# A graph network's two layers on one core: seven lots with the clearing on ScalarE's queue, h added by TensorE, zeroes by ScalarE, and six early chunks of the node pass

## The chip, the cores and the metric

One core of a Trainium2 chip runs the kernel. The metric is the device time of one execution in microseconds. PE is TensorE (PEld its weight loads), DVE is VectorE, ACT is ScalarE, POOL is GpSimd, SP is SyncE, which here only issues transfers. A name with q (SPq) is that engine's instruction queue.

## What is computed

There are 3125 nodes with 128 features, and 53125 edges, sorted by dst.

```python
h = jnp.maximum(_layernorm(x, axis=-1), 0.0)
# first layer: side[src] += edge_weight * h[dst]
x = x + (h + 3 * side) / 4
h = jnp.maximum(_layernorm(x, axis=-1), 0.0)
# second layer, per dst: softmax over its edges, for each feature
m = h[src] + edge_attr
a = exp(m - max(m)) / sum(exp(m - max(m)))
agg = sum(m * a)
x = x + relu(agg @ mlp_w.T + mlp_b) * scale + h
```

## The kernel before, in words

**Tiling.** Nodes lie in 25 blocks of 125 (NBLK, NP_), worked in seven chunks of four blocks, the last of one (CHUNKS). Edges lie in 104 groups of 512 (G, GROUP), four lanes of 128. A group's dst nodes all fall in a window of 64 rows of h.

**First layer, groups.** The groups are taken in a mixed order (ORDER) in 13 classes of eight. For each step n, SP loads the window of h (hwin, L535, eight slots), DVE marks which row each edge uses (L1266, after PE spreads the numbers in L945), PE multiplies (L989, into ps_b), ACT scales by the edge weights into msg (L759, eight slots), and POOL scatters four times 128 rows into a table in memory, sorted_table (L674), at places that DVE and PE work out every fourth step (L896 to L918, L1202 to L1233). ACT's step n waits until group n - 8 has been scattered.

**First layer, lots.** The table has a section for each lot, a run of classes. LOTS gives for each: classes, partitions, rows per partition and block, and the least number of rows that are surely written. The rest is cleared beforehand from a tile of zeroes (clear_lot, L493, on SP's queue: lot 0 at the start, the others at steps 2, 12, 16 and 20). POOL waits for a lot's clearing before its first scatter into it. When a lot's groups are scattered, its rows are read back in units (load_unit, L514, SP; six ring slots), DVE builds a 0/1 matrix for each row (pick_unit, L1235), PE sums by it (sum_unit, L920, L938), and DVE adds the chunk's sum, times 0.75, to x (add_side, L1250). SPANS says at which steps of the groups a lot's units run (16 to 24, 56 to 84, 88 to 108, 108 to 114); the last lot's seven units come after all groups, and POOL builds three of its matrices (L678 to L687). Loads run four steps ahead (AHEAD). At step 6 DVE adds 0.25 h to x over all blocks (L1306), at step 10 it clears the accumulator of the second layer (L1310, 128 x 6378).

**Start.** Norm statistics by chunk (L1145 to L1166), h by ACT and, for the last block of each chunk, by POOL (norm_last, L655); SP writes h to a table, each chunk in two transfers of 112 and 13 partitions (L503). DVE then works out the block numbers (L1188 to L1200). SP's first window waits for all these writes (L533).

**Second layer.** After the last lot, h is made again and written (L564), and POOL gathers rows of it for each group (L695, four slots; each waits for the sum of the group four before, L1421). DVE, ACT and PE then run a pipeline of five steps' depth over groups. It ends in the node pass: nine chunks of three blocks, the last of one (OUTS). For the first EARLY = 4 of them the logarithm and exponential (L834, L838, at once for all 1500 columns), the aggregates on DVE (L1428, L1431, L1435), the product with mlp_w (L1059) and relu (L829) lie between the last groups (early(t), at odd or even t); their last product (L1069) and the add on DVE (finish, L1443) and everything for the other five chunks come after the groups. There POOL does one of DVE's multiplications (L703).

**Names the change and the prediction touch:** LOTS, SPANS, EARLY (L51, L109, L123); clear_lot; the writes of h; norm_last; count_blocks and find_places (semaphores merged only); sum_unit, add_side, w_t (L1279); the order of PE's work ahead of step 0 (L948 to L959); SP's preload of edge attributes (L552).

Of the kernel before, what the change touches and what calls it, by code (L numbers as in the profile page):

```python
# [50 lines left out]
LOTS = ((1, 114, 2, 100), (5, 120, 8, 672), (4, 112, 7, 528), (2, 112, 4, 224), (1, 114, 2, 100))  # L51
# [3 lines left out]
CLEARERS = 32  # L55
ROUND = 1.5 * 2 ** 23
# [6 lines left out]
def gnn_kernel(nc, x, src, dst, edge_attr, edge_weight, mlp_w, mlp_b, scale, out):  # L63
# [45 lines left out]
    SPANS = ((16, 24), (56, 84), (88, 108), (108, 114))  # L109
# [13 lines left out]
    EARLY = 4  # L123
# [26 lines left out]
    with ExitStack() as ctx:  # L150
# [66 lines left out]
        minus = sb("minus", [P, P])  # L217
        tally = sb("tally", [BN, len(LOTS)])
# [63 lines left out]
        window_cols = sem("window_cols")  # L282
        eps_ready = sem("eps_ready")
# [9 lines left out]
        xh_done = sem("xh_done")  # L293
        h_written = sem("h_written")
        src_real = sem("src_real")
# [25 lines left out]
        own_done = sem("own_done")  # L321
        run_done = sem("run_done")
        based = sem("based")
        base_done = sem("base_done")
# [21 lines left out]
        minus_ready = sem("minus_ready")  # L346
# [38 lines left out]
        side_summed = sem("side_summed")  # L385
# [8 lines left out]
        agg_again = sem("agg_again")  # L394
# [84 lines left out]
        def _(sp):  # L479
# [13 lines left out]
            def clear_lot(q):  # L493
                sp.dma_start(spare_places(q), zeros[0:CLEARERS, 0:CLEAR_ROWS[q] * ROW]
                             .rearrange("p (a c) -> p a c", a=1).to_broadcast([CLEARERS, NBLK, CLEAR_ROWS[q] * ROW])) \
                  .then_inc(cleared[q], 16)

            clear_lot(0)
            CLEAR_STEPS = (2, 12, 16, 20)
# [26 lines left out]
            for n in range(STEPS + AHEAD):  # L526
                if n < G:
# [4 lines left out]
                    if n == 0:  # L532
                        sp.wait_ge(h_written, 32 * NCH)  # L533
# [3 lines left out]
                if n in CLEAR_STEPS:  # L537
                    clear_lot(1 + CLEAR_STEPS.index(n))
# [13 lines left out]
                if n in range(3 * SLOTS, 4 * SLOTS):  # L552
                    if n == 3 * SLOTS:
# [3 lines left out]
                    k = n - 3 * SLOTS  # L557
# [56 lines left out]
        def _(pool):  # L614
            nc.gpsimd.memset(prev_g[:, :], -1).then_inc(lists_set, 1)
# [518 lines left out]
        def _(dve):  # L1134
# [149 lines left out]
            for n in range(STEPS):  # L1284
# [46 lines left out]
                for u in units_at(n + 1):  # L1331
                    pick_unit(u)
# [282 lines left out]
```

## Time and profile before

| | us |
|---|---|
| median of 3 runs (lowest, highest) | 1181.49 (1180.3, 1184.05) |
| the profiled execution's own time | 1183.9 |
| its span in the trace | 1182.1 |
| POOL busy | 838.6 (71%) |
| PE busy | 925.1 (78%) |
| DVE busy | 730.5 (62%) |
| ACT busy | 565.3 (48%) |
| mean granted clock of TensorE | 0.847 of full speed |

Times in the rows below are from the span's start; the execution has 1.8 us more around the span. In a timeline, a row gives start and duration in us, the engine, the line, the operation, the tile written and read, the count that is merged into it, and in brackets how long the engine was idle before it and what ended that idling. "Issue" there means that nothing the profile shows was waited for.

### The profile page before, as it was taken

To read this page: it belongs to the slowest core of one execution; us is meant where nothing else is said; L and a number is where in the kernel's file an instruction comes from. 1 tells how busy PE (TensorE), PEld (TensorE's weight loads), DVE (VectorE), ACT (ScalarE), POOL (GpSimd) and SP (SyncE) were. 2 spreads that over 40 slices of the span, in tenths; PEclk is the share of its full clock that TensorE was granted. 3 is DMA by queue.
4 is the path that set the end of the run, shared out by engine and by line. 5 is a ranking of instruction groups with operands and counts; after the bars stand their busy time and mean duration, and the time that the engine had idled before them with its cause. 6 is when DMAs were issued, how large, how long until landed. Compare 5 with 4: busy or idle time off the path is not lost.

```text
span 1182.1 us, 19309 instructions
## 1 busy us (share of the span) xinstructions
PE 925.1 (78%) x5311; PEld 760.2 (64%) x5311; DVE 730.5 (62%) x1109; ACT 565.3 (48%) x1760; POOL 838.6 (71%) x902
## 2 busy tenths in 40 slices
PE   2576999975899995997736778777787877788885
PEld 1454876653788884887734666666666666667664
DVE  7263544422365553466465777788777877777884
ACT  3222233222122222121044777777777777778874
POOL 5487777777777777777447777777777777777741
PEclk9999955555587876699876999999999999998988
DMA  7798531111665625568433333333333433333312
GB/s 197 177 203 210 171 92 62 61 63 59 175 162 136 182 78 150 152 195 237 138 97 77 105 102 107 105 107 104 107 106 105 107 106 104 104 103 102 90 36 56
DMA packets 83738, 142.70 MB, mean 121 GB/s; under 512 B 18941, under 2 KB 44067, under 8 KB 83671
## 3 DMA queue, kind: packets, MB, share of 16 engines
q1 hardware_dynamic: 56231, 85.78, 27.9%
q0 software_dynamic: 26624, 55.43, 16.0%
q10 hardware_dynamic: 816, 0.70, 0.2%
q8 instruction: 29, 0.48, 0.2%
q14 instruction: 38, 0.31, 0.1%
HBM read 95.38 MB, written 46.46 MB: 120 GB/s over the span
## 4 chain that ended last, share of the span: by engine, by line
POOL 46%; PE 26%; issue 17%; DMA 5%; DVE 3%; ACT 2%; SPq 0%; ACTq 0%; POOLq 0%; DVEq 0%
POOL msg L695 32%; POOL sorted_table L674 13%; PE ps_sum L938 12%; PE ps_b L989 7%; DMA ring<-sorted_table 3%; PE ps_cap L916 2%; PE ps_mt L945 2%; DMA sorted_table<-msg,place_t 1%; ACT hs L723 1%; POOL bank L685 1%; PE ps_sum L1040 1%; DVE bank L1266 1%; DVE bank L1244 1%; DMA xs<-in_x_dram 0%; DMA msg<-h_table,rows 0%
## 5 line engine op out<-in xcount | busy, mean ns | idle before, releaser
L674 POOL DMA_INDIRECT sorted_table<-msg,place_t x416 | 407.5, 980 | 147.8 <-issue 122.6
L695 POOL DMA_INDIRECT msg<-h_table,rows x416 | 396.3, 953 | 138.1 <-issue 125.9
L759 ACT ACTIVATE msg<-ps_b,w_t 128x128 f32<-128x128 f32 x416 | 118.4, 367 | 269.9 <-PE ps_b L989 269.9
L1040 PEld LDWEIGHTS ps_sum<-bank 128*128 128x128 f32 x1664 | 208.1, 196 | 55.9 <-issue 51.4
L938 PE MATMUL ps_sum<-ring,bank 112*125 112x128 f32 (+2 forms) x1150 | 181.1, 326 | 53.9 <-DVE bank L1244 35.3
L989 PE MATMUL ps_b<-hwin,bank 64*128 64x128 f32 x832 | 181.4, 383 | 45.5 <-DVE bank L1266 17.1
L938 PEld LDWEIGHTS ps_sum<-ring,bank 112*125 112x125 f32 (+2 forms) x1150 | 170.8, 235 | 62.3 <-issue 49.1
L1040 PE MATMUL ps_sum<-bank 128*128 128x64 f32 x1664 | 202.4, 276 | 1.6 <-DVE bank L1405 1.6
L1266 DVE TENSOR_SCALAR bank<-ps_mt,part_col 64x512 f32<-64x512 f32 x104 | 77.2, 742 | 202.2 <-PE ps_mt L945 202.2
L989 PEld LDWEIGHTS ps_b<-hwin,bank 64*128 64x128 f32 x832 | 154.9, 276 | 68.1 <-DVE bank L1266 32.0
L1398 DVE TENSOR_TENSOR_SCAN bank<-ps_cap,bank 128x511 f32<-128x511 f32 x104 | 133.1, 1280 | 3.7
L1421 DVE TENSOR_TENSOR m<-m,msg 128x512 f32<-128x512 f32 x104 | 72.4, 696 | 100.6 <-DMA msg<-h_table,rows 100.6
L1394 DVE TENSOR_TENSOR_SCAN bank<-ps_cap,bank 128x512 f32<-128x512 f32 x104 | 132.6, 1275 | 2.0 <-ACT bank L775 1.6
L1018 PE MATMUL ps_cap<-cap_g,identb 104*128 104x512 bf16 x104 | 42.3, 407 | 100.4 <-DVE bank L1398 100.4
L1244 DVE TENSOR_TENSOR bank<-ps_mt,ring 112x875 f32<-112x875 f32 (+4 forms) x74 | 82.0, 1117 | 62.6 <-DMA ring<-sorted_table 43.4
L1028 PE MATMUL ps_b<-m,minus 128*128 128x512 f32 x208 | 114.3, 633 | 0.0
L782 ACT ACTIVATE far<-iota_w,rel_minus 128x64 f32<-128x64 f32 x416 | 110.6, 341 | 0.0
L775 ACT COPY bank<-ps_mt 128x512 f32<-128x512 f32 x104 | 61.0, 587 | 63.3 <-PE ps_mt L1050 63.2
L1018 PEld LDWEIGHTS ps_cap<-cap_g,identb 104*128 (+1 forms) x104 | 10.2, 98 | 122.1 <-issue 101.5
L1050 PE MATMUL ps_mt<-ident,m 128*128 128x128 f32 x416 | 65.5, 282 | 18.0 <-DVE m L1421 18.0
L753 ACT COPY msg<-low_t 128x4 f32<-128x4 f32 x104 | 21.6, 208 | 112.2 <-DMA sorted_table<-msg,place_t 112.2
L1405 DVE TENSOR_TENSOR bank<-m,ps_b 128x512 f32<-128x512 f32 x104 | 69.2, 666 | 8.9 <-ACT ps_b L822 8.5
(153 smaller groups left out, 1027.4 us busy)
## 6 DMA issues: line engine op xcount, KB each, us to landing
m<-in_edge_attr_dram SPq DMA_DIRECT2D x103, 256.0 KB
ring<-sorted_table SPq DMA_DIRECT2D x25, 495.0 KB
ring<-sorted_table SPq DMA_DIRECT2D x25, 404.2 KB
sorted_table<-msg,place_t POOLq DMA_INDIRECT x416
msg<-h_table,rows POOLq DMA_INDIRECT x416
ring<-sorted_table SPq DMA_DIRECT2D x12, 470.2 KB
ring<-sorted_table SPq DMA_DIRECT2D x12, 462.0 KB
sorted_table<-m SPq DMA_DIRECT2D x1, 3712.5 KB, 23.1
```

The costliest lines, as they stand in the source:

```text
L674: nc.gpsimd.indirect_dma_start(sorted_table[:, :], bass.IndirectOffsetOnAxis(ap=place_t[:, n, j:j + 1], axis=0), msg[:, s, j, :], None).th ...
L695: nc.gpsimd.indirect_dma_start(gathered[:, g % LANDING, j, :], None, h2_table[:, :], bass.IndirectOffsetOnAxis(ap=rows[:, g, j:j + 1], axi ...
L759: copied = nc.scalar.activation(msg[:, s, j, 0:D], ps_b[:, b, j, :], ACT.Copy, scale=w_t[:, g, j:j + 1])
L782: nc.scalar.activation(far[:, j, :], iota_w[:, :], ACT.Abs, bias=rel_minus[:, bass.ds(g, 1), j:j + 1].rearrange("p a j -> p (a j)")) \
L938: mm = pe.matmul(ps_sum[0:NP_, k % 2, at:at + D], picks[0:of, t, i * wide + r, :], ring[0:of, u % RING, i * wide + r, 0:D], start=(r == 0) ...
L989: mm = pe.matmul(ps_b[:, b, j, :], here[:, b, j, :], hwin[:, s, :], start=True, stop=True)
L1028: pe.matmul(ps_b[:, b, :, :].rearrange("p j c -> p (j c)"), minus[:, :], m[:, (k - 2) % SLOTS, :, :].rearrange("p j c -> p (j c)"), start= ...
L1040: mm = pe.matmul(ps_sum[:, b, q * WINDOW:(q + 1) * WINDOW], ec[:, b, q, j, :], oh[:, b, j, :], start=(j == 0), stop=(j == LANES - 1))
L1244: nc.vector.tensor_tensor(picks[0:of, u % PICKS, 0:wide, :], nodes[0:of, :].rearrange("p (a n) -> p a n", a=1) .to_broadcast([of, wide, NP_]),
L1266: nc.vector.tensor_scalar(here[:, n % 2, :, :], ps_mt[0:WINDOW, 0, :].rearrange("p (e j) -> p j e", j=LANES), part_col[0:WINDOW, 0:1], Non ...
L1394: nc.vector.tensor_tensor_scan(now, ps_cap[:, 0, :], mt[:, b, :], before, ALU.min, ALU.max).then_inc(scan_done, 1)
L1398: nc.vector.tensor_tensor_scan(back, ps_cap[:, 0, GROUP - 1:0:-1], back, mx[:, c, GROUP - 1:GROUP], ALU.min, ALU.max) \
```

## The change

It does the following. (1) LOTS becomes seven lots, SPANS six spans that end at step 111. (2) clear_lot moves to ACT's queue: lot 0 before the norm, the others after ACT's steps 2, 8, 12, 16, 20 and 24. (3) SP writes only the 112 partitions of h; POOL writes the other 13 (write_short), one chunk behind norm_last. (4) The 0.25 h is added by PE into the sums of lot 0 with a scaled identity; the 0.75 goes into the edge weights, so that add_side is a plain add. (5) ACT clears the accumulator by eight copies at steps 32 to 39. (6) part_col and the block numbers are made earlier, sum_base(0) before the second transposes, the near numbers later. (7) In a step DVE adds a chunk's sum before it picks the next unit. (8) EARLY is 6. (9) SP preloads edge attributes at steps 40 to 47. Some semaphores are merged, which changes no order.

```diff
-LOTS = ((1, 114, 2, 100), (5, 120, 8, 672), (4, 112, 7, 528), (2, 112, 4, 224), (1, 114, 2, 100))
+LOTS = ((1, 114, 2, 100), (2, 112, 4, 224), (3, 120, 5, 376), (3, 120, 5, 376), (2, 112, 4, 224), (1, 114, 2, 100),
+        (1, 114, 2, 100))
+ZERO_CUTS = 8
-    SPANS = ((16, 24), (56, 84), (88, 108), (108, 114))
+    SPANS = ((16, 28), (32, 52), (56, 78), (80, 96), (96, 107), (107, 111))
-    EARLY = 4
+    EARLY = 6
...
             for c, ch in enumerate(CHUNKS):
                 sp.wait_ge(h_done, ch[-1] - c)
                 sp.wait_ge(h_last, c + 1)
-                for p0, p1 in PARTS:
-                    sp.dma_start(blocks(h_table[0:N, :])[p0:p1, ch[0]:ch[-1] + 1, :],
-                                 hs[p0:p1, ch[0]:ch[-1] + 1, :]).then_inc(h_written, 16)
+                sp.dma_start(blocks(h_table[0:N, :])[0:WIDE, ch[0]:ch[-1] + 1, :],
+                             hs[0:WIDE, ch[0]:ch[-1] + 1, :]).then_inc(h_written, 16)
...
-                        sp.wait_ge(h_written, 32 * NCH)
+                        sp.wait_ge(h_written, 16 * NCH)
+                        sp.wait_ge(short_written, 16 * NCH)
...
-                if n in CLEAR_STEPS:
-                    clear_lot(1 + CLEAR_STEPS.index(n))
...
-                if n in range(3 * SLOTS, 4 * SLOTS):
+                if n in range(5 * SLOTS, 6 * SLOTS):
...
+            def write_short(c, ch):
+
+                pool.wait_ge(h_done, ch[-1] - c)
+                pool.wait_ge(h_last, c + 1)
+                nc.gpsimd.dma_start(blocks(h_table[0:N, :])[WIDE:NP_, ch[0]:ch[-1] + 1, :],
+                                    hs[WIDE:NP_, ch[0]:ch[-1] + 1, :]).then_inc(short_written, 16)
+
             for c, ch in enumerate(CHUNKS):
                 norm_last(c, ch, shift_done, h_raw, h_last)
+                if c >= 1:
+                    write_short(c - 1, CHUNKS[c - 1])
+            write_short(NCH - 1, CHUNKS[-1])
...
+            CLEAR_STEPS = (2, 8, 12, 16, 20, 24)
+            act.wait_ge(zeroed, 1)
+            clear_lot(0)
             normalize(0, h_done, 1)
...
                 copied.then_inc(msg_ready, 1)
+                if n in CLEAR_STEPS:
+                    clear_lot(1 + CLEAR_STEPS.index(n))
+                if n in range(32, 32 + ZERO_CUTS):
+                    n0, n1 = COLS * (n - 32) // ZERO_CUTS, COLS * (n - 31) // ZERO_CUTS
+                    nc.scalar.copy(acc_t[:, :, n0:n1], zero_col[:, 0:1].rearrange("p (a c) -> p a c", a=1)
+                                   .to_broadcast([P, 2, n1 - n0])).then_inc(acc_zero, 1)
...
+                    if q == 0:
+                        pe.matmul(ps_sum[0:NP_, k % 2, at:at + D], quarter[0:NP_, 0:NP_], hs[:, a, :],
+                                  start=True, stop=False)
...
+            pe.wait_ge(marks_made, 5 + 2 * BATCH)
+            pe.wait_ge(blocks_told, 3)
+            pe.wait_ge(base_ready, 1)
+            spread_blocks(0)
             pe.wait_ge(near_done, 1)
             spread_near(0)
-            pe.wait_ge(marks_made, 5 + 2 * BATCH)
-            pe.wait_ge(blocks_told, 3)
-            spread_blocks(0)
             pe.wait_ge(lists_loaded, 16 * 9)
             turn_list(w_g, ps_sum[:, 0, :])
+            sum_base(0)
             pe.wait_ge(low_done, 1)
             turn_list(low_f, ps_sum[:, 1, :])
-            pe.wait_ge(base_ready, 1)
-            sum_base(0)
             sum_places(0)
...
                 norm_stats(0, ch)
+                if c == 0:
+                    block_numbers()
...
-            nc.vector.tensor_copy(w_t[:, :, :], turned(ps_sum[:, 0, :])).then_inc(lists_ready, 1)
+            nc.vector.tensor_scalar(w_t[:, :, :], turned(ps_sum[:, 0, :]), 0.75, None, ALU.mult).then_inc(lists_ready, 1)
...
-                if n == 6:
-
-                    dve.wait_ge(h_done, NBLK - NCH)
-                    dve.wait_ge(h_last, NCH)
-                    nc.vector.scalar_tensor_tensor(out=xs[0:NP_, :, :], in0=hs[:, :, :], scalar=0.25,
-                                                   in1=xs[0:NP_, :, :], op0=ALU.mult, op1=ALU.add).then_inc(xh_done, 1)
-                    dve.wait_ge(xh_done, 1)
                 if n == 10:
-                    nc.vector.memset(acc_t[:, :, :], 0.0).then_inc(acc_zero, 1)
...
-                for u in units_at(n + 1):
-                    pick_unit(u)
                 for q in range(LAST):
                     for c in range(NCH):
                         if chunk_end(q, c) + 1 == n:
                             add_side(q, c)
+                for u in units_at(n + 1):
+                    pick_unit(u)
```

## Rows read from the trace of the kernel before

**Rows 1.** The page: the span, and the chain that ended last, by engine.
```profile
span 1182.1 us, 19309 instructions
...
POOL 46%; PE 26%; issue 17%; DMA 5%; DVE 3%; ACT 2%; SPq 0%; ACTq 0%; POOLq 0%; DVEq 0%
```

**Rows 2.** Lines L674, L695: count, ns least/median/most, first and last start.
```profile
L674 POOL DMA_INDIRECT sorted_table<-msg,place_t x416: 954/958/6381, 32.2 to 573.6; - x139
...
L695 POOL DMA_INDIRECT msg<-h_table,rows x416: 940/944/1837, 616.6 to 1138.4; - x139
```

**Rows 3.** Timelines of POOL and of DVE, 47 to 90 us.
```profile
55.85 0.96 POOL L674 DMA_INDIRECT sorted_table<-msg,place_t  x1 [8.51 <-ACT msg L759]
...
64.42 3.49 DVE L1306 SCALAR_TENSOR_TENSOR xs<-hs,xs 125x3200 f32<-125x3200 f32 x1
...
64.68 4.06 POOL L674 DMA_INDIRECT sorted_table<-msg,place_t  x1 [0.30 <-issue]
...
81.67 6.38 POOL L674 DMA_INDIRECT sorted_table<-msg,place_t  x1 [0.30 <-issue]
...
81.78 5.37 DVE L1310 MEMSET bank<- 128x6378 f32 x1 [1.28 <-issue]
```

**Rows 4.** Timeline of all engines, 28 to 53 us.
```profile
28.36 0.58 SPq L494 DMA_DIRECT2D sorted_table<-m  x1
...
29.69 11.13 SPq L535 DMA_DIRECT2D hwin<-h_table  x5
...
52.33 1.78 PEld L989 LDWEIGHTS ps_b<-hwin,bank 64*128 64x128 f32 x8 [12.89 <-issue]
```

**Rows 5.** Timeline of all engines, 18 to 29 us.
```profile
18.43 0.76 POOL L662 TENSOR_SCALAR hs<-hs 125x128 f32<-125x128 f32 x1
...
25.30 3.02 SPq L535 DMA_DIRECT2D hwin<-h_table  x3
...
28.69 2.07 PE L989 MATMUL ps_b<-hwin,bank 64*128 64x128 f32 x8
```

**Rows 6.** Stretch: its us, busy us (count) PE, PEld, DVE, ACT, POOL; clock, DMA share, GB/s.
```profile
300.00:540.00 240.00, 225.81 (x1262) 196.53 (x1262) 122.81 (x172) 59.89 (x241) 182.05 (x191) 0.75 0.56 153
```

**Rows 7.** The chain in order of time, 290 to 390 us: start, us, what.
```profile
299.36 3.75 PE ps_sum L938 x16
303.10 2.00 PE ps_b L989 x8
...
324.46 2.00 PE ps_b L989 x8
...
369.69 1.85 PE ps_sum L938 x16
371.55 1.08 PE ps_b L989 x8
...
387.48 1.08 PE ps_b L989 x8
```

**Rows 8.** Timeline of POOL, 590 to 605 us.
```profile
592.61 4.62 POOL L685 TENSOR_SCALAR bank<-iota_n,ring 114x125 f32<-114x125 f32 x8 [1.94 <-DMA ring<-sorted_table]
600.29 4.62 POOL L685 TENSOR_SCALAR bank<-iota_n,ring 114x125 f32<-114x125 f32 x8 [3.06 <-DMA ring<-sorted_table]
```

**Rows 9.** Timelines of DVE and POOL, 1080 to 1082 us.
```profile
1080.54 0.54 DVE L1428 TENSOR_TENSOR bank<-bank,ring 128x375 f32<-128x375 f32 x1
...
1080.64 1.26 POOL L695 DMA_INDIRECT msg<-h_table,rows  x1 [0.30 <-issue]
```

**Rows 10.** Timeline of all engines, 1162 to 1176 us.
```profile
1162.89 5.47 POOL L703 TENSOR_TENSOR bank<-bank,ring 128x375 f32<-128x375 f32 x5 [23.54 <-ACT ring L838]
...
1170.64 0.29 DVE L1435 SCALAR_TENSOR_TENSOR bank<-bank 128x125 f32<-128x125 f32 x1
...
1171.05 0.55 DVE L1443 TENSOR_TENSOR rs<-rs,ps_cap 125x384 f32<-125x384 f32 x1
...
1175.91 0.28 DVE L1443 TENSOR_TENSOR rs<-rs,ps_cap 125x128 f32<-125x128 f32 x1
```

More of the change, by code:

```diff
@@ L1104, in _ @@
                 turn_nodes(0)
-                pe.wait_ge(side_summed, 1)
+                pe.wait_ge(side_added, len(LOTS) * NCH + 1)
                 for c, ch in enumerate(CHUNKS):
@@ L1143, in _, with block_numbers @@
             nc.vector.memset(w_g[LATE_ROWS:G, :], 0.0).then_inc(lists_set, 1)
+            def block_numbers():
+                dve.wait_ge(part_told, 1)
+                nc.vector.tensor_scalar(block_col[:, 0:1], part_col[:, :], float(-(NBLK // 2)), 1.0 / NBLK, ALU.add, ALU.mult) \
+                  .then_inc(nodes_ready, 1)
+                dve.wait_ge(nodes_ready, 1)
+                nc.vector.tensor_scalar(block_col[:, 1:2], block_col[:, 0:1], ROUND, None, ALU.add).then_inc(nodes_ready, 1)
+                dve.wait_ge(nodes_ready, 2)
+                nc.vector.tensor_scalar(block_col[:, 2:3], block_col[:, 1:2], -ROUND, float(-NBLK), ALU.add, ALU.mult) \
+                  .then_inc(nodes_ready, 1)
+                dve.wait_ge(nodes_ready, 3)
+                nc.vector.tensor_tensor(block_col[:, 0:1], part_col[:, :], block_col[:, 2:3], ALU.add).then_inc(nodes_ready, 1)
+                dve.wait_ge(nodes_ready, 4)
+                for q in range(len(LOTS)):
+                    nc.vector.tensor_scalar(lot_col[:, q:q + 1], block_col[0:BN, 0:1], float(LOT_ROOM[q]),
+                                            float(LOT_AT[q] - 1), ALU.mult, ALU.add).then_inc(nodes_ready, 1)
             def norm_stats(turn, ch):
@@ L1186, in _ @@
             nc.vector.tensor_copy(base_row[:, :], ps_cap[0:1, 1, 0:G]).then_inc(base_ready, 1)
-            dve.wait_ge(window_cols, 3)
-            nc.vector.tensor_scalar(block_col[:, 0:1], part_col[:, :], float(-(NBLK // 2)), 1.0 / NBLK, ALU.add, ALU.mult) \
-              .then_inc(nodes_ready, 1)
-            dve.wait_ge(nodes_ready, 1)
-            nc.vector.tensor_scalar(block_col[:, 1:2], block_col[:, 0:1], ROUND, None, ALU.add).then_inc(nodes_ready, 1)
-            dve.wait_ge(nodes_ready, 2)
-            nc.vector.tensor_scalar(block_col[:, 2:3], block_col[:, 1:2], -ROUND, float(-NBLK), ALU.add, ALU.mult) \
-              .then_inc(nodes_ready, 1)
-            dve.wait_ge(nodes_ready, 3)
-            nc.vector.tensor_tensor(block_col[:, 0:1], part_col[:, :], block_col[:, 2:3], ALU.add).then_inc(nodes_ready, 1)
-            dve.wait_ge(nodes_ready, 4)
-            for q in range(len(LOTS)):
-                nc.vector.tensor_scalar(lot_col[:, q:q + 1], block_col[0:BN, 0:1], float(LOT_ROOM[q]),
-                                        float(LOT_AT[q] - 1), ALU.mult, ALU.add).then_inc(nodes_ready, 1)
+            dve.wait_ge(dst_real, 1)
+            nc.vector.tensor_scalar(rel_f[:, :], dst_f[:, :], dst_f[:, 0:1], None, ALU.subtract).then_inc(rel_done, 1)
+            dve.wait_ge(rel_done, 1)
+            nc.vector.tensor_copy(near_g[:, :], rel_f[:, :]).then_inc(near_done, 1)
             def count_blocks(t):
                 dve.wait_ge(block_spread, t + 1)
-                nc.vector.tensor_scalar(own, own, block_col[0:BN, 0:1], None, ALU.is_equal).then_inc(own_done, 1)
-                dve.wait_ge(own_done, t + 1)
+                nc.vector.tensor_scalar(own, own, block_col[0:BN, 0:1], None, ALU.is_equal).then_inc(rank_steps, 1)
+                dve.wait_ge(rank_steps, 2 * t + 1)
                 nc.vector.tensor_tensor_scan(run, own, zero_col[0:BN, 0:1].to_broadcast([BN, GROUP]), 0.0, ALU.add, ALU.add).then_inc(run_done, 1)
@@ L1256, in add_side @@
                     dve.wait_ge(side_added, k - NCH + 1)
[L1257 removed]
+                nc.vector.tensor_tensor(
                     out=xs[0:NP_, a0:a1, :], in0=ps_sum[0:NP_, k % 2, 0:(a1 - a0) * D].rearrange("p (a c) -> p a c", c=D),
[L1259 removed]
+                    in1=xs[0:NP_, a0:a1, :], op=ALU.add).then_inc(side_added, 1)
             def mark_near(n):
```

64 lines of the change are left out of this document (32 added, 32 removed).

## The prediction

> **What bounds the kernel now.** I read the page's span and its chain by engine first [rows 1]: GpSimd (POOL) leads with 46%, TensorE (PE) has 26%, and "issue", which is mostly the gap between POOL's own instructions, 17%. Then the two lines behind POOL's share [rows 2]. L674, the scatter, runs from 32.2 to 573.6 us; L695, the gather, from 616.6 to 1138.4. A scatter takes 0.958 us plus a gap of 0.30 (the gap stands in [rows 3]), 1.26 us in all, so 415 of them take 523 us. They took 541.4. The missing 18 us are what the scatter stage can lose at most; the gathers (521.8/415 = 1.257 us each, against 0.944 and a gap of 0.30 to 0.31) lose 3 to 5. So there are five pieces: start (32.2), scatters (541.4), changeover (573.6 + 1.0 to 616.6, 42.0), gathers (521.8), tail (1139.3 to 1182.1, 42.8).
>
> Where are the 18 us? [Rows 3] put POOL and VectorE (DVE) side by side. At 55.85 POOL had been idle 8.51 us, waiting for ScalarE's (ACT's) message. A scatter at 64.68 took 4.06 us and ends with DVE's add of h (L1306, 64.42 + 3.49); one at 81.67 took 6.38 and ends just after DVE's memset of the accumulator (81.78 + 5.37). These two excesses are 3.1 + 5.4 = 8.5 us. Together 17 of 18.
>
> The 8.5 us of idling come from a queue [rows 4]: SyncE (SP) issues the clearing of lot 1 at 28.36, then five window loads take 11.13 us to issue, and PE waits 12.89 us for the fourth window at 52.33.
>
> **The change part by part, in us against the profiled execution (1183.9; the median of the runs is 1181.5, so the sum is taken off both).**
>
> *h through TensorE, ACT zeroes.* The DVE add L1306 goes; PE gets one 0.25 x h matmul per block (25, or 50 records) in lot 0. The memset becomes eight ACT copies, which lie beside POOL's 5.05 us a group: ACT was busy for 59.9 of 240 us in that stage [rows 6]. Both long holds of POOL vanish: **-8.5** [rows 3]. Bounds 0 (if they are caused by something else that stays) and -8.5. That POOL's end follows DVE's twice makes me take all of it. The Trainium skill, page "SBUF — State Buffer", section "SBUF: two separate sides", says a VectorE operation in a two-port mode, or with two SBUF inputs against a GpSimd one that reads SBUF, holds the shared ports exclusively; by that rule the same 8.5 goes, and ACT's copies hold nothing.
>
> *Clearing on ACT's queue.* Lot 1's clearing no longer stands ahead of windows 3 to 7 in SP's queue. **-8.5**, bounds 0 and -8.5. Against it: there are six clearings instead of four inside the groups, 16.9 MB instead of 13.5 in all (from the tuple LOTS), and they now run beside windows and scatters rather than in line with the windows. ACT issues them behind its messages, with PE a few groups ahead of POOL as cover; without that cover each issue could cost POOL what SP's issue took, 0.58 [rows 4] and more when the queue is full. I take **+1.0**, bounds 0 and +8.5 (the same stall back in another place).
>
> *Start.* The block numbers move ahead, but into DVE's chain of statistics, so they delay the rest by what they save later; sum_base(0) no longer sits behind the transposes. That shortens the path of places by some 2 us, but it does not decide any more: h does. SP's 14 writes become 7, and POOL issues the 7 of 13 partitions between its own norm_last pairs. Before, POOL's last piece of h was done at 18.43 + 0.76 and SP issued window 0 at 25.30; PE began at 28.69 and POOL at 32.24, 6.9 after the window's issue [rows 5]. No row has a direct transfer issued by POOL; nearest is its scatter, 1.26 with gap [rows 2]. Seven are 8.8, less some 2 of POOL's gaps there, plus 1 that the numbers shift DVE: the last write is issued near 27, the window near 28 to 29.5 instead of 25.3. The window's slack before PE was about 1. SP's first window now waits for POOL's writes, and every later window stands behind it. So **+2.3**, bounds -1 (the writes cost POOL almost nothing) and +6 (DVE's casts hold POOL's writes as in [rows 3]).
>
> *Seven lots, more even spans.* By the lots, the sums of L938 go from 1150 to 1200 records, and 50 for h. Between steps 16 and 104 there are 1007 records in 88 steps, 11.4 a step; before, 14 to 18 a step from step 56 on. Is PE still faster than POOL's 5.05 a group? [Rows 7], from the chain in order of time: at full clock four steps with 16 records each take 387.48 - 371.55 = 15.93, 3.98 a step, of which 16 records are 1.85; so a step of 11.4 records is 3.45. At half clock three steps take 324.46 - 303.10 = 21.36, 7.12 a step, of which 3.75 are the records; with 11.4, 6.04. The granted clock between 300 and 540 was 0.75 [rows 6], half of the time at each of the two levels: (1/3.45 + 1/6.04)/2 steps per us, 4.4 us a step. PE stays ahead of POOL. **0**; the cover is PE's lead of up to eight groups (msg has eight slots). The 20 further DVE picks and 14 further adds hide beside it too. New waits cost nothing there: PE's first unit waits for h's writes and DVE's step 10, both long past at step 16, and the edge loads that SP moves from steps 24 to 31 to 40 to 47 are first wanted by the gathers. Picks now follow the adds, which can only free a bank sooner.
>
> *The changeover.* One would hope for a gain, since the last chunks of lot 3 ran beside and after the last scatters. But the last lot's seven loads set it: POOL's picks began at 592.61 and 600.29 when their loads landed, two loads in 7.68, 3.84 each [rows 8], and the first could only be issued once the scatters had landed (573.6 + 1.0 + some 2). Six at 3.84 bring 600. The last lot has the same shape. **0**, bounds 0 and -5 (if the loads land sooner with lot 5 out of the way).
>
> *Six early chunks.* Two more aggregates among the last groups cost DVE 0.54 + 0.54 + 0.55 each, 3.3 in all; beside the first of these a gather took 1.26 instead of 0.94 [rows 9]. If most of what the gathers lose is due to the four, two more cost POOL **+1.3** (bounds 0 and 2.5). DVE may come to the last group later by up to 3.3; gathers pace it until then, I take **+1.0**, bounds 0 and 3.3. The logs and exponentials of 2250 rather than 1500 columns are hidden likewise.
> In the tail five chunks become three (875 columns left instead of 1625). DVE's aggregates of the five ended at 1170.64 + 0.29, 8.0 after POOL's first at 1162.89; the finishes went from 1171.05 to 1175.91 + 0.28, five in 5.1 [rows 10]. Three chunks at 875/1625 need 4.3 for aggregates, 3.7 less, and two finishes fewer give 2.1; the two extra early finishes before it cost DVE 1.2, and two fewer logs and exponentials give 0.9. -5.5, bounds -3 and -7.5.
>
> **Sum**: -8.5 - 8.5 + 1.0 + 2.3 + 0 + 0 + 1.3 + 1.0 - 5.5 = -16.9. The profiled execution would become 1167.0, the median 1164.6; I say 1165.
>
> **Rivals.**
> 1. *The new queue brings the stall back.* Clearings, windows, lot 0's loads and scatters all compete until about 150 us. For it: 3.4 MB more to clear, and the DMA share in the early slices was high already. Against it: the windows are 32 KB each and no longer in line. Then the 8.5 stays: 1173. The Trainium skill, page "DMA: Bandwidth & Descriptors", section "Issuing engines are not separate DMA queues", says ACT and SP feed the same 16 engines, so spreading buys no bandwidth; by it windows gain only their place in line. Chance 0.17.
> 2. *The last lot is served sooner.* If lot 3's remainder, not the load rate, held those landings, the changeover gives 5 more: 1160. Chance 0.15.
> 3. *Six early chunks don't pay.* DVE comes late to the last groups by as much as the tail gives (5.5): 1170. Chance 0.08.
> 4. *TensorE becomes the bound, slower than before.* With f the share of time at half clock, PE's rate is f/6.04 + (1 - f)/3.45. From step 16, about 10 groups into POOL's work, PE may take 94 x 5.05 / 88 = 5.4 a step without starving POOL; that is f = 0.84. All at half clock costs 88 x (6.04 - 5.4) = 56: 1221. For it: evenly spread sums leave no dense stretch that raises the clock. Against it: 0.75 granted with PE near full [rows 6]. Chance 0.06.
> 5. *The early gains are eaten* (start +6, holds moved to POOL's other neighbours): within 0.3% of before, 1180. Chance 0.04.
> The forecast holds 0.50.
>
> **Numbers.** 0.3% is 3.5 us, about what a measurement of this kernel can tell from none; faster means under 1178. Cases 1 to 3 and the forecast are faster, less a few hundredths for their upper bounds: 0.87; same 0.06; slower 0.07. The range, 1155 to 1177, takes in rivals 1 to 3 and the bounds of start and changeover; rivals 4 and 5 are outside.
>
> **What would show it.** Right: no scatter over 2 us; no DVE operation over 2 us before 120; PE's wait near 52 gone; first scatter near 34.5, last near 558.5; changeover 42; gathers' stretch 523; from last gather to end 38 to 39. Wrong: POOL waiting for ACT over 5 us in one place after the start; a granted clock near 0.5 from 300 to 540 with PE full and POOL idle; the last lot's loads landing less than 3 us apart; the first scatter after 38.

## The result, and the profile after

The changed kernel takes 1171.14 us (median of 4 runs, 1169.28 to 1171.78) where the kernel before, beside it on the same chip, takes 1182.77 (4 runs, 1180.3 to 1184.12). The ratio is 0.9895, with an interval from 0.9869 to 0.9921: faster by 1.05%, 11.6 us. The profiled execution took 1171.4 us, 12.5 less than that of before (1183.9). The prediction said 1165, so the gain is about two thirds of the forecast.

The two lines behind POOL, as in [rows 2] (count, ns least/median/most, first and last start):

```profile
L676 POOL DMA_INDIRECT sorted_table<-msg,place_t x416: 952/958/1092, 30.3 to 564.4; - x139
...
L697 POOL DMA_INDIRECT msg<-h_table,rows x416: 942/944/1883, 606.9 to 1130.6; - x139
```

Cut into five pieces as in the prediction, in us. The fourth ends with the start of the last gather and the fifth begins there, so the fifth is 0.9 longer than the tail of 42.8 in the prediction:

| piece | before | forecast | after | off the forecast |
|---|---|---|---|---|
| start, to the first scatter | 32.2 | +2.3 | 30.3 (-2.0) | -4.3 |
| scatters, first to last | 541.4 | -16.0 | 534.1 (-7.3) | +8.7 |
| changeover | 42.0 | 0 | 41.6 (-0.4) | -0.4 |
| gathers, first to last | 521.9 | +1.3 | 523.8 (+1.9) | +0.6 |
| last gather's start to the end | 43.7 | -4.5 | 39.0 (-4.7) | -0.2 |

The tail's forecast holds both of its terms (+1.0 for DVE late, -5.5). The last column adds to 4.4, the difference between 1167.0 and 1171.4. Two pieces miss by much, with opposite signs: the start came out 4.3 shorter than forecast, and that hides half of the 8.7 that the scatters miss. The count of 1092 ns as the longest scatter says that both long holds of [rows 3] are gone. So is POOL's 8.51 us of idling at 55.85. Yet the scatter stage gave back 7.3 us and not 16: something new took about 9.

Here it is, in a timeline of all engines from 78 to 156 us:

```profile
81.08 7.28 SPq L529 DMA_DIRECT2D hwin<-h_table  x1
...
100.28 1.20 DVE L1273 TENSOR_TENSOR bank<-ps_mt,ring 114x1000 f32<-114x1000 f32 x1 [16.27 <-DMA ring<-sorted_table]
101.69 0.76 PE L960 MATMUL ps_sum<-hs,quarter 125*125 125x128 f32 x2 [14.39 <-issue]
...
125.11 0.32 ACTq L743 DMA_DIRECT2D sorted_table<-m  x1
...
134.40 1.20 DVE L1273 TENSOR_TENSOR bank<-ps_mt,ring 114x1000 f32<-114x1000 f32 x1 [8.04 <-DMA ring<-sorted_table]
...
135.74 0.76 PE L960 MATMUL ps_sum<-hs,quarter 125*125 125x128 f32 x2 [9.58 <-DVE bank L1273]
...
142.30 1.14 ACT L770 ACTIVATE msg<-ps_b,w_t 128x128 f32<-128x128 f32 x4 [15.98 <-PE ps_b L1014]
...
143.72 0.95 POOL L676 DMA_INDIRECT sorted_table<-msg,place_t  x1 [7.58 <-ACT msg L770]
...
151.49 0.96 POOL L676 DMA_INDIRECT sorted_table<-msg,place_t  x1 [3.02 <-ACT msg L770]
```

Read it from the bottom. POOL idles 7.58 and 3.02 us, 10.6 in all, for ACT's messages. ACT had waited 15.98 for PE, PE 9.58 for DVE's pick and, earlier, 14.39 in front of another sum; DVE waited 16.27 and 8.04 for loads of lot 0. The chain of waits, in order of time, shows these two loads themselves:

```profile
78.73 21.53 DMA ring<-sorted_table
...
114.97 19.40 DMA ring<-sorted_table
```

A load of 470 KB takes 21.53 and 19.40 us there. Clearings are issued by ACT at 74.72, 108.22, 125.11 and 157.00, and one of the larger kind takes 19.8 us (the median of four) from issue to landing, by the page's list of DMA issues:

```profile
sorted_table<-m ACTq DMA_DIRECT2D x4, 2887.5 KB, 19.8
```
In the stretches of these loads the sixteen DMA engines are full (columns as in [rows 6]):

```profile
75.00:90.00 15.00, 11.38 (x41) 8.57 (x40) 3.38 (x7) 4.61 (x20) 11.34 (x13) 1.00 1.00 231
120.00:135.00 15.00, 5.24 (x34) 3.97 (x32) 3.82 (x5) 2.45 (x10) 11.48 (x12) 0.73 0.99 252
```

In the first stretch POOL is served (11.34 us busy of 15 is its full pace), in the second too, but PE works only 5.24 us of the 15. POOL lives on the messages that PE and ACT had made ahead of it, and this lead is used up when it starts to idle at 136.1 (143.72 less 7.58).

The start is the other large miss, to the good side. L914 is PE's first product for the marks of the places; in the kernel before it is L896, shown last:

```profile
19.72 0.64 PE L914 MATMUL ps_cap<-block_g,batches 104*100 104x512 bf16 x1 [1.91 <-DVE base_row L1225]
...
22.16 1.17 POOL L660 DMA_DIRECT2D h_table<-hs  x2 [0.39 <-POOL hs L654]
...
30.27 1.09 POOL L676 DMA_INDIRECT sorted_table<-msg,place_t  x1 [6.93 <-ACT msg L770]
```
```profile
20.42 0.66 PE L896 MATMUL ps_cap<-block_g,batches 104*100 104x512 bf16 x1
```

POOL's seven direct writes took 0.60 to 0.85 us each, not the 1.26 of a scatter, and the last was issued by 23.33, not 27. SP's queue issued the first window at 24.60 (25.30 before, [rows 5]).

The last lot and the changeover stayed as they were (timeline of POOL and the queues):

```profile
566.85 17.39 SPq L515 DMA_DIRECT2D ring<-sorted_table  x7
...
576.28 4.65 POOL L687 TENSOR_SCALAR bank<-iota_n,ring 114x125 f32<-114x125 f32 x8 [10.97 <-DMA ring<-sorted_table]
...
583.15 4.62 POOL L687 TENSOR_SCALAR bank<-iota_n,ring 114x125 f32<-114x125 f32 x8 [2.23 <-DMA ring<-sorted_table]
...
589.93 4.62 POOL L687 TENSOR_SCALAR bank<-iota_n,ring 114x125 f32<-114x125 f32 x8 [2.16 <-DMA ring<-sorted_table]
```

Two loads between picks, 6.8 us, 3.4 a load; [rows 8] had 3.84. In the tail POOL's multiplications, its part of the node pass, are three instead of the five of [rows 10]:

```profile
1156.18 2.33 POOL L705 TENSOR_TENSOR bank<-bank,ring 128x375 f32<-128x375 f32 x3 [24.65 <-ACT ring L856]
...
1163.60 0.28 DVE L1467 TENSOR_TENSOR rs<-rs,ps_cap 125x128 f32<-125x128 f32 x1
```

From the start of the multiplications to the end of DVE's last add (L1467) it is 7.7 us, where [rows 10] give 1162.89 to 1176.19, 13.3. From the last gather to the multiplications it is 25.6 instead of 24.5. And TensorE as the bound of the long stretch, rival 4:

```profile
300.00:540.00 240.00, 237.56 (x1267) 205.53 (x1266) 127.72 (x210) 58.84 (x240) 182.06 (x191) 0.72 0.54 151
```

PE is busy 237.56 of 240 at 0.72 of full speed, but POOL has the 182.06 of before ([rows 6]): not starved.

The runs below include one slow execution, of the kernel before in set 2 (1818.67 us at a granted clock of 0.526); the ratios leave it out.

### The profile page after: what moved, and what is told of

Its sections match the earlier page's. It is cut to its first block, busy times and chain, and to the rows that moved or that the text cites. A ratio compares the mean times of both kernels' runs of the same rounds, so it can differ in the third digit from the quotient of the medians.

```text
span 1169.6 us, 19640 instructions
## 1 busy us (share of the span) xinstructions
PE 948.1 (81%) x5407; PEld 785.7 (67%) x5407; DVE 732.6 (63%) x1150; ACT 569.0 (49%) x1764; POOL 832.9 (71%) x907
## 4 chain that ended last, share of the span: by engine, by line
POOL 36%; PE 35%; issue 14%; DMA 7%; DVE 4%; ACT 2%; SPq 1%; ACTq 0%; DVEq 0%; POOLq 0%
POOL msg L697 33%; PE ps_sum L963 15%; PE ps_b L1014 11%; DMA ring<-sorted_table 6%; PE ps_cap L934 3%; PE ps_mt L970 3%; POOL sorted_table L676 3%; DVE bank L1295 1%; POOL bank L687 1%; PE ps_sum L960 1%; PE ps_cap L914 1%; DMA sorted_table<-msg,place_t 1%; PE ps_sum L1065 1%; DVE stats L1188 0%; DVE bank L1273 0%
## 5 line engine op out<-in xcount | busy, mean ns | idle before, releaser
L676 POOL DMA_INDIRECT sorted_table<-msg,place_t x416 | 398.5, 958 | 143.5 <-issue 122.9
L963 PE MATMUL ps_sum<-ring,bank 120*125 120x128 f32 (+2 forms) x1200 | 214.1, 348 | 32.0 <-DVE bank L1273 18.2
L963 PEld LDWEIGHTS ps_sum<-ring,bank 120*125 120x125 f32 (+2 forms) x1200 | 201.1, 257 | 40.6 <-issue 33.1
L1014 PE MATMUL ps_b<-hwin,bank 64*128 64x128 f32 x832 | 171.5, 367 | 13.2 <-DVE bank L1295 12.7
L1014 PEld LDWEIGHTS ps_b<-hwin,bank 64*128 64x128 f32 x832 | 145.8, 261 | 34.3 <-DVE bank L1295 22.2
L1273 DVE TENSOR_TENSOR bank<-ps_mt,ring 120x625 f32<-120x625 f32 (+4 forms) x94 | 87.5, 943 | 58.7 <-DMA ring<-sorted_table 57.7
L1053 PE MATMUL ps_b<-m,minus 128*128 128x512 f32 x208 | 117.2, 648 | 0.0
L1051 PEld LDWEIGHTS ps_b<-ident,bank 128*128 128x128 f32 x416 | 67.7, 205 | 4.8 <-issue 1.9
## 6 DMA issues: line engine op xcount, KB each, us to landing
sorted_table<-m ACTq DMA_DIRECT2D x4, 2887.5 KB, 19.8
```

What stands on the lines that cost most here:

```text
L676: nc.gpsimd.indirect_dma_start(sorted_table[:, :], bass.IndirectOffsetOnAxis(ap=place_t[:, n, j:j + 1], axis=0), msg[:, s, j, :], None).th ...
L963: mm = pe.matmul(ps_sum[0:NP_, k % 2, at:at + D], picks[0:of, t, i * wide + r, :], ring[0:of, u % RING, i * wide + r, 0:D], start=(r == 0 ...
L1014: mm = pe.matmul(ps_b[:, b, j, :], here[:, b, j, :], hwin[:, s, :], start=True, stop=True)
L1053: pe.matmul(ps_b[:, b, :, :].rearrange("p j c -> p (j c)"), minus[:, :], m[:, (k - 2) % SLOTS, :, :].rearrange("p j c -> p (j c)"), start= ...
L1273: nc.vector.tensor_tensor(picks[0:of, u % PICKS, 0:wide, :], nodes[0:of, :].rearrange("p (a n) -> p a n", a=1) .to_broadcast([of, wide, NP_]),
```

## The experiments

Theory A: lot 0's loads, which now run beside clearings on another queue, land so late twice that PE's lead is used up; the 10.6 us of idling come from that. All else in the change works. PE's lead is the number of groups that it is ahead of POOL, at most eight. The rivals of A stand in the expectations. The twelve runs came in three sets, each on one chip with the kernel before beside it; medians are compared within a set, across sets only ratios. "Scatters" is first to last start, of the profiled execution. None of the twelve leaves out any part of the computation. The changed kernel was run again in set 2 only (e0), so e1 to e4 are compared with it by ratios and by the stages of the traces. Their expectations in us are for a kernel before of 1182.77; their ratios give 1178.7, 1161.7, 1171.5 and 1166.3 there, each inside what theory A expected or within 1.2 us of it.

| run | median us (runs) | ratio to before, interval | scatters | POOL's idling before 170, after the start |
|---|---|---|---|---|
| the change, with its own before | 1171.14 (4) | 0.9895, 0.9869 to 0.9921 | 534.1 | 7.6 + 3.0 |
| before, set 1 | 1188.93 (13) | 1 | | |
| e1_clear_sp | 1184.76 (10) | 0.9966, 0.9951 to 0.9981 | 543.7 | 5.3 + 9.1 + 1.3 + 4.4 |
| e2_clear_late | 1166.42 (4) | 0.9822, 0.9792 to 0.9853 | 524.3 | none over 1 |
| e3_dve_zero | 1176.99 (4) | 0.9905, 0.9869 to 0.9941 | 534.9 | 5.2 |
| e4_late_dve_zero | 1172.87 (4) | 0.9861, 0.9832 to 0.9891 | 530.0 | none over 1 |
| before, set 2 | 1184.02 (13) | 1 | | |
| e0_after_again | 1169.89 (4) | 0.9889, 0.9839 to 0.9939 | 535.3 | 6.3 + 4.9 |
| e5_early4 | 1174.88 (7) | 0.9933, 0.9909 to 0.9958 | 534.4 | 7.4 + 3.0 |
| e6_old_lots | 1171.66 (5) | 0.9910, 0.9879 to 0.9942 | 534.3 | 10.2 |
| e8_sp_writes | 1170.89 (6) | 0.9904, 0.9876 to 0.9931 | 535.0 | 5.8 + 5.1 |
| before, set 3 | 1183.10 (11) | 1 | | |
| e10_late_loads | 1164.67 (5) | 0.9820, 0.9796 to 0.9844 | 525.2 | none over 1 |
| e7_two_queues | 1173.84 (6) | 0.9913, 0.9886 to 0.9939 | 535.6 | 5.4 + 5.4 |
| e9_late_two_queues | 1163.16 (5) | 0.9826, 0.9804 to 0.9848 | 524.8 | none over 1 |
| e2_again | 1161.65 (5) | 0.9814, 0.9790 to 0.9837 | 525.5 | none over 1 |

**e1: the clearings on SP's queue, at the same six steps.** The lines leave ACT's loop and stand in SP's behind the window of the step; lot 0's clearing moves to SP as well.
```diff
-                if n in CLEAR_STEPS:
-                    clear_lot(1 + CLEAR_STEPS.index(n))
...
+                if n in CLEAR_STEPS:
+                    clear_lot(1 + CLEAR_STEPS.index(n))
```


> The changed kernel with clear_lot back on SyncE's queue, at SyncE's steps 2, 8, 12, 16, 20 and 24. Theory A (the stall was moved, not removed: what stands in line with the clearing waits for it, windows on SyncE's queue, or lot 0's loads beside it on ACT's): GpSimd idles about 8 us near 50 us again, and lot 0's loads still wait; 1173 to 1182. Rival B (the queue does not matter, only the number of bytes cleared): 1171, with the same GpSimd wait near 143 us and none near 50.

The stall near 52 is back and the later ones are larger:
```profile
52.60 0.96 POOL L686 DMA_INDIRECT sorted_table<-msg,place_t  x1 [5.27 <-ACT msg L771]
...
126.98 0.96 POOL L686 DMA_INDIRECT sorted_table<-msg,place_t  x1 [9.06 <-ACT msg L771]
```
Scatters take 543.7 us. ACT's queue is worth some 9 us against the same clearings in line, so the queue is part of the gain. But even in line the loads of lot 0 are late, the first by more than in the changed kernel (chain of waits):
```profile
92.73 25.92 DMA ring<-sorted_table
```
So the later stall does not need a second queue. It needs clearings under way beside these loads, as e2 and e10 show.

**e2 and e2 again: later clearings.** The edge preload moves from steps 40 to 47 to steps 88 to 95, as it waits for the clearings; both places lie behind the stall, which begins at 136 us, near POOL's step 21.
```diff
-            CLEAR_STEPS = (2, 8, 12, 16, 20, 24)
+            CLEAR_STEPS = (2, 8, 29, 53, 54, 79)
```


> The changed kernel with the clearings on ACT's queue at steps 2, 8, 29, 53, 54 and 79 instead of 2, 8, 12, 16, 20 and 24, and the preload of edge attributes from step 88 instead of 40. Theory A (lot 0's ring loads of 20 us each beside the clearings make TensorE late, and that is GpSimd's 10.6 us of idling at 143 to 154 us): the idling goes, 1171 - 10.6 = 1160.5. Rival C (TensorE is late at 143 us because the sums and the h matmuls of lot 0 are too many for its clock): the idling stays, 1171.

> The late clearings again, on this chip, as the measure for the combination and to see whether the gain over the changed kernel holds: theory A expects 0.980 to 0.984, scatters 523 to 527 us first to last; if the gain of the first run was chance, 0.987 to 0.991.

Scatters 524.3 and 525.5 us, no idling of POOL over 1 us behind the start, and DVE's waits for loads between 60 and 165 us fall from 30.4 in the changed kernel to 1.3 in e2. The ratio came out at 0.9822 and 0.9814, on two chips. Rival C (PE late by its own work in lot 0) falls, as that work is unchanged. Theory A holds so far, but this run takes clearings away altogether from that time.

**e10: the loads moved instead of the clearings.**
```diff
-    SPANS = ((16, 28), (32, 52), (56, 78), (80, 96), (96, 107), (107, 111))
+    SPANS = ((28, 38), (38, 54), (56, 78), (80, 96), (96, 107), (107, 111))
```


> The changed kernel with one edit: lot 0's loads begin twelve steps later (span 28 to 38 in place of 16 to 28, lot 1's 38 to 54 in place of 32 to 52); the clearings stay on ACT's queue at steps 2 to 24. This takes lot 0's loads away from the clearings without moving a clearing. Theory A (the loads and the clearings share the DMA engines and each makes the other late, POOL is starved through ACT, PE and DVE) expects the idling of POOL at 144 to 155 us gone (under 3 us), the scatters first to last at 524 to 529 us in place of 534 to 535, and 5 to 10 us less than the changed kernel. Rival D (the clearings alone, beside the window loads and the scatters, starve it, and e2 gained by taking the clearings away) expects 533 to 537 us of scatters and the same time within 2 us.

This is the run that separates them. All six clearings are at the steps where the change puts them. In time the later three come sooner, at 89.89, 105.04 and 125.99 instead of 108.22, 125.11 and 157.00, since ACT is not held up between them. The DMA engines are nearly as full as they were (the share in the stretches is the last column but one):
```profile
75.00:90.00 15.00, 13.85 (x50) 10.47 (x49) 6.01 (x10) 4.97 (x21) 11.42 (x12) 1.00 0.99 228
120.00:135.00 15.00, 12.67 (x46) 9.77 (x46) 6.96 (x13) 4.45 (x18) 11.35 (x13) 1.00 0.93 240
```
PE is busy 12.67 us of the second stretch instead of 5.24, the idling is gone and the scatters take 525.2 us. Rival D, the clearings by themselves, falls. One load still meets a clearing, and is as slow (chain of waits):
```profile
125.10 17.03 DMA ring<-sorted_table
```
PE waited only 3.81 us behind it, and POOL did not wait at all. e9 has one of 17.10 too, and the kernel before one in its chain, with no idling of POOL behind any:
```profile
99.06 15.45 DMA ring<-sorted_table
```
The eight kernels with the later stall all have two such loads in their chains: 21.5 and 19.4 in the changed kernel, 21.3 and 18.7 in its repetition, 23.8 and 22.8 in e6, 25.9 and 12.6 in e1, 21.1 to 21.5 and 17.3 to 18.7 in e3, e5, e7 and e8. So in seven of them the stall goes with the second late load. I read it as coming before PE has won its lead back, which no run varied by itself. e1 is the exception: its 9.06 us of idling end at 126.98, before its second load is issued at 132.31, so there one load of 25.92 us used up the lead, with the windows late too.

**e3 and e4: DVE zeroes the accumulator at step 10, ACT does not,** in the changed kernel and in e2.
```diff
-                if n in range(32, 32 + ZERO_CUTS):
-                    ...
                 if n == 10:
+                    nc.vector.memset(acc_t[:, :, :], 0.0).then_inc(acc_zero, ZERO_CUTS)
```


> The changed kernel with the accumulator cleared by one VectorE memset at step 10 as before, instead of ACT's eight copies. Theory A (GpSimd waits for TensorE at 143 us anyway, so a hold ahead of it is paid out of that wait): GpSimd's long scatter of 6.4 us is back, its wait near 143 us is some 5 shorter, 1171 to 1172. Rival D (the hold adds wherever it lies): 1171 + 5.4 = 1176.5.

> The kernel with late clearings (steps 2, 8, 29, 53, 54, 79; preload from step 88) and the VectorE memset at step 10. Theory A: with the wait near 143 us gone nothing hides the hold, so 5.4 over the one with late clearings, about 1166. Rival D gives the same 5.4 here, but also beside the changed kernel; rival E (ACT's copies cost TensorE or ACT as much as the memset costs GpSimd): no difference between the two, 1160.5.

The hold is back in both; in e4's timeline of POOL and DVE:
```profile
69.16 6.46 POOL L676 DMA_INDIRECT sorted_table<-msg,place_t  x1 [0.30 <-issue]
...
69.33 5.37 DVE L1329 MEMSET bank<- 128x6378 f32 x1 [1.28 <-issue]
```
What it costs differs. In e4, without the later stall, 530.0 - 524.3 = 5.7 us, and 6.45 in the medians. In e3 534.9 against the 534.1 and 535.3 of the changed kernel, nearly nothing: the 5.5 us of hold turn up as idling saved, 5.2 left of 10.6. A POOL that was held early reaches ACT's late message later by as much, and waits less for it. So the removal of the hold and that of the stall cannot be priced apart in this kernel: with the stall, the memset's removal is worth 0 to 1 us of the scatter stage; without it 5.7.

**e0: the changed kernel again.** It is the file of the change, unedited.


> The changed kernel as it is, as the measure for the runs beside it on this chip (the runs before it were on another one, where the kernel before took 1188.9 us). Theory A (the early gains are partly eaten by a stall of POOL that the lot 0 loads cause beside the clearings, the rest of the change works) and its rival B (the tail and the start hold the gain, the scatter stage is unstable from run to run) differ in this: A expects the idling of POOL again between steps 19 and 22, 8 to 12 us of it, and a ratio of 0.988 to 0.992; B expects it elsewhere or not at all, with a first-to-last scatter span that differs from 534.1 us by over 5.

The idling is at the same places, 11.2 us; the stall is no chance. The first scatter came at 31.9, not 30.3.

**e5: four early chunks.**
```diff
-    EARLY = 6
+    EARLY = 4
```


> The changed kernel with four chunks of the last node pass within the groups instead of six. Theory A puts the tail's gain (43.7 to 39.0 us from the last gather's start to the end) down to the six chunks: the tail is back at 43 to 45 us, the gathers at 521.9 us instead of 523.8 (two chunks' ReLU, matmuls and moves leave the groups), so 3 to 4.5 us slower than the changed kernel. Rival C (the tail's gain is luck of the clock, and the two more chunks cost in the groups what they save behind) expects the same time within 1.5 us.

3.2 to 5.0 us slower than the three other kernels of its set; its interval overlaps theirs, so the time alone decides little. The trace does (start of the multiplications, and DVE's last add):
```profile
1154.48 5.41 POOL L705 TENSOR_TENSOR bank<-bank,ring 128x375 f32<-128x375 f32 x5 [21.92 <-ACT ring L856]
...
1167.15 0.28 DVE L1467 TENSOR_TENSOR rs<-rs,ps_cap 125x128 f32<-125x128 f32 x1
```
12.95 us between them, against 7.8 in e0 (1155.13 to 1162.95): 5.1 for two chunks. The other kernels with six chunks have 7.4 to 7.8 too, but for 8.6 and 8.9 in e7 and e9. Part of that is given back ahead of it: from the last gather to the multiplications it is 22.9 us here, 23.8 to 28.1 in the others. From the last gather to the end it is 40.9 us, where theory A had expected 43 to 45, a miss: the kernel before, with four early chunks too, had 43.7, and what else made these 2.8 us is open. With six chunks it is 37.0 (e0) to 40.7, so the two chunks are worth 0.2 to 3.9 us of the tail as a whole. The gathers took 522.7 against 522.6 in e0, so in this pair the two chunks cost POOL nothing among the groups.

**e6: the five lots of before,** with their spans and clearings at steps 2, 12, 16 and 20.
```diff
-    SPANS = ((16, 28), (32, 52), (56, 78), (80, 96), (96, 107), (107, 111))
+    SPANS = ((16, 24), (56, 84), (88, 108), (108, 114))
```


> The changed kernel with the five lots of before, their spans, and the clearings at steps 2, 12, 16 and 20. If the stall of 10.6 us at 143 to 154 us comes from loads of lot 0 that share the DMA engines with clearings, the lots themselves matter only through which clearings stand beside those loads: the clearing of the 8-row lot (672 rows) at step 12 is then longer and the stall is 5 to 15 us. The lots as such are priced at 0 by the prediction: within 3 us of the changed kernel. The rival: many small lots are what shortens the scatter stage (no wait for a large lot's table), then this run is over 4 us slower and the added idling of POOL stands at another place than 140 to 160 us.

1.8 us above e0 with overlapping intervals, scatters 534.3, a stall of 10.2 us at 141.60. The lots are worth nothing that these runs can tell, as forecast.

**e8: SP writes all of h.**
```diff
-                if c >= 1:
-                    write_short(c - 1, CHUNKS[c - 1])
-            write_short(NCH - 1, CHUNKS[-1])
...
+                sp.dma_start(blocks(h_table[0:N, :])[WIDE:NP_, ch[0]:ch[-1] + 1, :],
+                             hs[WIDE:NP_, ch[0]:ch[-1] + 1, :]).then_inc(short_written, 16)
```


> The changed kernel with both pieces of each of h's chunks written by SP's queue, as before, nothing on POOL's. The prediction gave POOL's writes a price at the start (+2.3 us for the start as a whole); the traces show 0.60 to 0.85 us for each of seven on POOL and the first scatter 2.0 us earlier than before. If it is the split that makes the start shorter, the first scatter goes back from 30.3 to about 31.5 to 32.3 us and the time rises by 1 to 2 us. The rival (the start is shorter since the marks of places stand ahead of it on DVE and PE, whoever writes h) expects the first scatter at 30.3 within 0.5 us and the time within 1 us of the changed kernel.

The first scatter came at 30.1, so POOL's writes neither shorten nor lengthen the start. From PE's first marks (L914 above) to the first scatter it is 10.4 to 10.6 us in this run, e0 and the changed kernel, whoever writes h, and 11.8 in the one trace of the kernel before; that much is left for the order of the small operations. In e0 SP issued the first window at 24.34, and PE began step 0 at 28.34, right behind its own small operations:
```profile
28.34 1.78 PEld L1014 LDWEIGHTS ps_b<-hwin,bank 64*128 64x128 f32 x8 [0.44 <-issue]
```
What lies ahead of the marks varies by some 2 us from one execution to another: the first scatter of the unchanged file stood at 30.3 and 31.9. So of the 2.0 us that the start gained, I put 1.3 down to the change.

**e7 and e9: two queues for the last lot,** in the changed kernel and in e2. SP issues every second load, ACT the others, ahead of its norms.
```diff
-            for u in range(FIRST_OF[LAST], len(UNITS)):
+            for u in range(FIRST_OF[LAST], len(UNITS), 2):
+            for u in range(FIRST_OF[LAST] + 1, len(UNITS), 2):
+                ...
+                act.dma_start(ring[0:LOT_PARTS[q], u % RING, 0:len(some) * LOT_ROWS[q], :]
```


> The changed kernel with every second load of the last lot issued on ACT's queue instead of SP's (the seven issues keep SP's queue for 17.4 us, and POOL waits for two of the loads, 2.2 us each; the DMA share is only 0.41 there). If the one queue sets the pace of the last lot, its picks stand 4.7 to 6 us apart instead of 6.8, and the changeover (last scatter to first gather) falls from 42 to 36 to 39 us, the time by 3 to 5 us. The rival: the loads themselves share the 16 engines at the rate of their rows, or what follows (norms, writes of h) sets the end of the changeover: 41 to 43 us, same time within 1.5 us. A third: ACT, which issues for some 2.5 us each ahead of the norms, is late with these: 44 us and more.

> Late clearings (as e2) and two queues for the last lot (as e7) together. e2 alone took 1166.4 us on a chip where the kernel before takes 1188.9 (0.982). If both act in different stages, their gains add: scatters 524 to 526 us and the changeover of e7; 0.982 less e7's gain. If e7 gains nothing, 0.981 to 0.984.

A miss: the changeover takes 41.8 and 41.9 us, against 41.6 in the changed kernel and in e2 again, and 39.7 to 42.7 over all runs. In e7's timeline the issues are in parallel and the picks no nearer:
```profile
568.45 13.38 SPq L515 DMA_DIRECT2D ring<-sorted_table  x4
568.50 7.56 ACTq L790 DMA_DIRECT2D ring<-sorted_table  x3
...
578.53 4.67 POOL L687 TENSOR_SCALAR bank<-iota_n,ring 114x125 f32<-114x125 f32 x8 [11.62 <-DMA ring<-sorted_table]
...
585.17 4.64 POOL L687 TENSOR_SCALAR bank<-iota_n,ring 114x125 f32<-114x125 f32 x8 [1.97 <-DMA ring<-sorted_table]
```
6.64 us between picks instead of 6.87, and the first pick later after the last scatter (12.6 us, 11.9 before). The queue does not set the loads' pace; what does, at a DMA share of 0.37 in that stretch, these runs leave open.

## Why the prediction was right and wrong

**The direction and the range were right:** 1171.1 lies in 1155 to 1177, and the kernel is faster by more than 0.3%. The forecast itself was 6 us too low, and one of the prediction's own signs of being wrong came: POOL waited 7.58 us for ACT in one place after the start.

**The step that failed** is the term "+1.0" for the clearings on ACT's queue, "run beside windows and scatters rather than in line". The mechanism was left out of the sum and stood in rival 1: clearings, windows and lot 0's loads compete until about 150 us, and a stall of 8.5 us comes back. So it went. Measured, the stall costs 8.6 to 9.8 us: 534.1 less the 524.3 to 525.5 of e2, its repetition and e10 (11.0 at most, with the 535.3 of e0). The name of the term was misleading too: e1, with the same clearings in line again, has the later stall as well. The cost belongs to clearings at steps 12 to 20 beside lot 0's loads, whichever queue issues them. With 1.0 in its place the scatter stage was forecast at 525.4; that is what e2 and e10 reach, so the other terms of that stage hold as a sum, and the upper bound of 8.5 was just too small. The error was one of reading. The sum weighed the clearings against the windows, 32 KB each, and took the cover from PE's lead. The transfer that suffers is lot 0's 470 KB load, PE's sums stand behind it, and in the changed kernel the lead is spent the second time. The kernel before already had a load of 15.45 us beside a clearing in its chain, with 11.71 us of waiting on DVE, which could have warned of it. The Trainium skill, page "DMA: Bandwidth & Descriptors", section "Issuing engines are not separate DMA queues", was cited for rival 1; the trace agrees, with a DMA share of 0.99 to 1.00 and loads of 19.4 and 21.5 us beside clearings of another queue.

**The holds, -8.5.** They are gone, and the memset's part is shown as a hold by e4 (5.7 us). That these DVE operations hold POOL was read rightly from ends that follow each other; why a memset, which reads no tile, does so is shown by no row. The part of the h add, 3.1, was not tried by itself. In this kernel, though, the two early savings were not additive with the new stall (e3); the sum had no term for that.

**The queue's stall near 52, -8.5.** Gone, and e1 brings 5.3 of it back at the same place.

**The start, +2.3.** Wrong in sign. Its price for POOL's writes, "nearest is its scatter, 1.26", was 1.5 to 2 times what they took (0.60 to 0.85). And its step that the path of places "does not decide any more: h does" failed: in e0 PE began right behind its small operations, 4.0 us after the first window was issued, and e8, where SP writes all of h, takes the same 10.4 us from the marks to the first scatter. The 1.3 us are near the lower bound of -1 that was written down. The change made the start 1.3 us shorter, and the execution profiled was one that started early (first scatter at 30.3, where the twelve runs have 30.1 to 32.4). That part is luck. This error of 4.3 covers half of the other.

**Lots and spans, 0; changeover, 0.** Within the spread, by e6 and by the rows: 0.4 off in the profile, where the runs differ by 3.0 in the changeover. The reason given for the changeover, that the loads set its pace, is borne out as far as the issuing queue goes (e7), though they came in 3.4 us each, not 3.84.

**Tail, +1.0 - 5.5, and gathers +1.3.** The tail's terms came out at +1.1 and -5.6 in the two profiles (25.6 for 24.5, 7.7 for 13.3). The second is borne out by e5 (5.1). That the first fits is in part luck: against e5's 22.9 the six-chunk runs lose 0.9 to 5.2 there. The gathers' 523.8 looked like the forecast, but its repetition has 522.6 and e5 522.7, so that agreement is within the spread, and the two chunks' price there is near 0.

**The rivals.** 1 is what happened, in place and size, and deserved more than 0.17, though the stall does not need the new queue (e1). 2 did not: the changeover stayed. 3 falls by e5. 4 falls by the stretch at 0.72 with POOL unstarved. 5 did not come.

**Better than both.** The clearings at 2, 8, 29, 53, 54 and 79 take 1161.65 us where the kernel before takes 1183.10 (0.9814), 8 to 10 us less than the change by the ratios; moving the loads instead does as well within the intervals (0.9820). The gain of both is the one idling; they were not put together, and two queues added nothing.

## What to carry to other kernels

When a bulk transfer moves to another queue, don't ask only whom it no longer stands in front of; list every transfer that will now be under way beside it, find the largest of them that an engine waits for, and look in the old trace for one that already overlapped. A lead of several steps can absorb a late transfer: here six kernels took one of 12.6 to 18.3 us without idling, and the one of 25.9 us in e1 was too long. The first of two in seven others, 21.1 to 23.8 us, was absorbed as well, the second not. Ask how long each is and how many come close together. Early savings on the pacing engine are real only if the next message is ready earlier too: a hold removed ahead of a stall lengthens the stall.

## What the runs showed that was not expected

- The same 470 KB load takes 3.4 us a piece in a row after the last scatter, and mostly 17 to 24 beside one clearing of 2.9 to 3.7 MB on another queue. A single window of 32 KB kept SP's queue 7.28 us at 81.08 in the same stretch.
- With the DMA engines full (0.99) the scatters of POOL kept their pace of 11.3 to 11.5 us busy in 15, and a clearing beside windows alone starved nobody (e10).
- The last lot's loads run at a DMA share of only 0.37 to 0.41, on one queue or two.
- A DVE memset of 128x6378 held one scatter for 5.5 us more (6.46 against 0.96), while with ACT's eight copies over the same tile no scatter took over 1.09 in the changed kernel, and none over 1.42 in any run without the memset.
